# A graph layer on one core: one gathered tile in every eleventh group is fetched row by row from SyncE's queue

## The edit

`ROW_GROUPS` are the groups 13, 24, 35, ..., 112, ten in all. In these GpSimd gathers five tiles instead of six. The 128 rows of the sixth are fetched into `row_tile` (two deep) by 128 plain copies of one row each, issued by SyncE. It reads the row numbers from `row_ids` in SBUF into registers, four at a time, and issues twelve rows in each group's turn, 1280 in all. TensorE adds that tile with a matmul of its own, after a wait for its 128 copies. To make room in SBUF, `dst_g` now lies in the memory of `w_raw`, and its load is issued after the stores of `proj` instead of before them. SyncE also waits for the stores of `proj` to land before it goes on with the edge attributes of group 2.

```diff
+ROWS_A_GROUP = 12
+ROW_GROUPS = tuple(range(13, LATE - 1, 11))
+ROW_LOADS = 4
+
+def gathered_tiles(g):
+    return LAST_TILES if g == LAST else DMA_TILES - (g in ROW_GROUPS)
+
+def gathered_by(g):
+    return sum(gathered_tiles(n) for n in range(g % 2, g + 1, 2))
...
-        dst_g = sb("dst_g", [GROUPS, GROUP], i32)
+        row_ids = sb("row_ids", [1, len(ROW_GROUPS) * P], i32)
+        row_tile = sb("row_tile", [P, 2, F])
+        dst_g = w_raw[0:GROUPS, :].bitcast(i32)
...
             for s in range(2):
                 sp.dma_start(e_raw[:, s, :], edge_rows[s]).then_inc(edge_in[s], 16)
-            sp.dma_start(dst_g[:, :], dst_rows).then_inc(dstg_in, 16)
             sp.dma_start(dst_i[:, :], dst_cols).then_inc(dst_in, 16)
+            sp.dma_start(row_ids[:, :], src_rows).then_inc(row_ids_in, 16)
...
+            sp.wait_ge(w_resting, 1)
+            sp.dma_start(dst_g[:, :], dst_rows).then_inc(dstg_in, 16)
...
+            def load_rows(first):
+                for i in range(first, min(first + ROWS_A_GROUP, len(ROW_GROUPS) * P), ROW_LOADS):
+                    n = i // P
+                    if i % P == 0 and n >= 2:
+                        sp.wait_ge(z_ready, ROW_GROUPS[n - 2] + 1)
+                    _, ids = nc.values_load_multi_w_load_instructions(row_ids[0:1, i:i + ROW_LOADS], engines=[sp.engine],
+                                                                      min_val=0, max_val=NODES - 1,
+                                                                      skip_runtime_bounds_check_because="sources are nodes, as for the gathers")
+                    for j, row in enumerate(ids):
+                        p = (i + j) % P
+                        sp.dma_start(row_tile[p:p + 1, n % 2, :], proj[ds(row, 1), :]).then_inc(rows_in[n], 16)
+
             next_sources(2, 0)
+            sp.wait_ge(row_ids_in, 16)
+            sp.wait_ge(proj_out, 16 * CHUNKS)
             for g in range(2, GROUPS):
                 load_edges(g, g % 2)
                 if g + 1 <= LATE:
                     next_sources(g + 1, (g + 1) % 2)
+                load_rows((g - 2) * ROWS_A_GROUP)
...
-                for t in range(tiles):
+                for t in range(gathered_tiles(g)):
                     nc.gpsimd.indirect_dma_start(
...
-                pe.wait_ge(gathered[s], 16 * (DMA_TILES * (g // 2) + tiles))
+                tiles = gathered_tiles(g)
+                pe.wait_ge(gathered[s], 16 * gathered_by(g))
...
-                        last = nc.tensor.matmul(z_ps[s][:, lo:hi], ident[:, :], rows[:, lo:hi], start=False, stop=True)
+                        stop = lo == 0 or g not in ROW_GROUPS
+                        last = nc.tensor.matmul(z_ps[s][:, lo:hi], ident[:, :], rows[:, lo:hi], start=False, stop=stop)
+                if g in ROW_GROUPS:
+                    n = ROW_GROUPS.index(g)
+                    pe.wait_ge(rows_in[n], 16 * P)
+                    last = nc.tensor.matmul(z_ps[s][:, tiles * F:DMA_TILES * F], ident[:, :], row_tile[:, n % 2, :], start=False, stop=True)
```

More of the change, by code:

```diff
@@ L25 @@
 LATE, LAST = GROUPS - 2, GROUPS - 1
+ROWS_A_GROUP = 12
+ROW_GROUPS = tuple(range(13, LATE - 1, 11))
+ROW_LOADS = 4
+assert P % ROW_LOADS == 0 and ROWS_A_GROUP % ROW_LOADS == 0 and ROWS_A_GROUP * 11 >= P
+def gathered_tiles(g):
+    return LAST_TILES if g == LAST else DMA_TILES - (g in ROW_GROUPS)
+def gathered_by(g):
+    return sum(gathered_tiles(n) for n in range(g % 2, g + 1, 2))
 TILES = -(-NODES // P)
@@ L41, with build @@
 ID_BASE = 8192
-def build(nc, x, src_cols, src_last, dst_cols, dst_rows, edge_rows, split_signs, w1a, w1b_rows, w2a, w2b, b2, proj, src_narrow, out):
+def build(nc, x, src_cols, src_rows, src_last, dst_cols, dst_rows, edge_rows, split_signs, w1a, w1b_rows, w2a, w2b, b2, proj, src_narrow, out):
     import concourse.bass as bass
@@ L149, in build @@
         parts0, parts1, parts2 = sem("parts0"), sem("parts1"), sem("parts2")
+        row_ids_in = sem("row_ids_in")
+        rows_in = [sem(f"rows_in{n}") for n in range(len(ROW_GROUPS))]
         gathered = [sem("gathered0"), sem("gathered1")]
@@ L267, in _, with gather @@
             pool.wait_ge(proj_out, 16 * CHUNKS)
-            def gather(g, s, tiles=DMA_TILES):
+            def gather(g, s):
                 if g >= 2:
                     pool.wait_ge(z_ready, g - 1)
-                for t in range(tiles):
+                for t in range(gathered_tiles(g)):
                     nc.gpsimd.indirect_dma_start(
@@ L275, in gather @@
                         bass.IndirectOffsetOnAxis(ap=src_sb[:, g * TPG + t:g * TPG + t + 1], axis=0)).then_inc(gathered[s], 16)
-            for g in range(LAST):
+            for g in range(GROUPS):
                 gather(g, g % 2)
-            gather(LAST, LAST % 2, LAST_TILES)
             pool.wait_ge(b2_in, 16)
@@ L653, in pick, with add_gathered @@
                 last.then_inc(picked, 1)
-            def add_gathered(g, s, tiles=DMA_TILES):
-                pe.wait_ge(gathered[s], 16 * (DMA_TILES * (g // 2) + tiles))
+            def add_gathered(g, s):
+                tiles = gathered_tiles(g)
+                pe.wait_ge(gathered[s], 16 * gathered_by(g))
                 rows = ring[:, s].rearrange("p t f -> p (t f)")
@@ L752, in _ @@
             last.then_inc(degree_ps, 1)
-            add_gathered(LAST, LAST % 2, LAST_TILES)
+            add_gathered(LAST, LAST % 2)
             for g, tiles in ((LATE, TPG), (LAST, LAST_TILES)):
@@ L793 @@
         "src_cols": np.ascontiguousarray(src_pad.reshape(-1, P).T),
+        "src_rows": np.concatenate([src_pad.reshape(-1, P)[g * TPG + DMA_TILES - 1] for g in ROW_GROUPS]).reshape(1, -1),
         "src_last": np.ascontiguousarray(src_pad[:GROUPS * GROUP].reshape(GROUPS, TPG, P)[:, DMA_TILES:].reshape(GROUPS, PICKED * P)),
```

## The computation

```python
h = jnp.maximum(_layernorm(x, axis=-1), 0.0)              # x: 3125 x 128
m = jnp.concatenate([h[src], edge_w], axis=1)             # 103125 edges, sorted by dst; edge_w has 3 columns
t = jax.nn.leaky_relu(m @ W1.T, negative_slope=0.01)
s = jax.ops.segment_sum(t, dst, num_segments=n_nodes)
deg = jax.ops.segment_sum(jnp.ones((dst.shape[0],)), dst, num_segments=n_nodes)
h_N = s / jnp.maximum(deg, 1.0)[:, None]
out = x + jax.nn.relu(jnp.concatenate([h, h_N], axis=1) @ W2.T + b2)
```

## Where the time went without the edit

| what | value |
|---|---|
| median of three runs | 948.1 us (947.11 to 949.31) |
| profiled execution, its own time | 945.76 us |
| its span | 943.9 us |
| TensorE matmul busy | 833.9 us (88%) |
| TensorE weight load busy | 715.0 us (76%) |
| VectorE busy | 773.5 us (82%) |
| GpSimd busy | 701.0 us (74%) |
| ScalarE busy | 136.9 us (14%) |
| mean granted TensorE clock | 0.986 |
| packets of the transfers, bytes | 66416, 65.96 MB |

### Profiler output for the unedited kernel

The page is one execution under the profiler, slowest core; times in us unless marked ns, Lnnn a source line. Parts: engine busy times, 40 slices in busy tenths (PEclk is TensorE's granted clock), DMA queues, the critical chain, the costliest instruction groups (busy, mean ns, idle before and its releaser), DMA issues.

```text
span 943.9 us, 30622 instructions
## 1 busy us (share of the span) xinstructions
PE 833.9 (88%) x12742; PEld 715.0 (76%) x12742; DVE 773.5 (82%) x1151; ACT 136.9 (14%) x175; POOL 701.0 (74%) x717
## 2 busy tenths in 40 slices
PE   4699899999999889899899899899999999899994
PEld 3577777778787777778787787777777778777784
DVE  7888788888888888888788788888888888788865
ACT  3511111111111111111111111111111111111122
POOL 3777777777777777777777777777777777777774
PEclk9889999999999999999999999999999999999997
DMA  6422222222222222222222222222222222222212
GB/s 162 116 65 68 68 65 68 66 67 72 68 66 67 67 65 68 67 66 67 65 70 68 65 68 66 66 66 68 68 66 69 70 67 68 66 67 66 67 36 69
DMA packets 66416, 65.96 MB, mean 70 GB/s; under 512 B 29996, under 2 KB 54690, under 8 KB 66244
## 3 DMA queue, kind: packets, MB, share of 16 engines
q0 software_dynamic: 22112, 45.33, 18.2%
q1 hardware_dynamic: 43436, 17.90, 7.2%
q10 hardware_dynamic: 696, 0.26, 0.1%
HBM read 60.17 MB, written 3.27 MB: 67 GB/s over the span
## 4 chain that ended last, share of the span: by engine, by line
POOL 70%; issue 23%; DVE 2%; PE 2%; DMA 1%; SPq 0%; ACT 0%; DVEq 0%; POOLq 0%
POOL ring L273 70%; DVE norm L374 1%; DMA last_i<-src_last 1%; PE ps L651 0%; PE ps L763 0%; DVE u_sb L603 0%; POOL norm L189 0%; DVE t_rest L493 0%; PE ps L662 0%; SPq L201 0%; DVE stats L380 0%; PE ps L671 0%; DVE t_low L496 0%; DMA ring<-proj,src_sb 0%; PE ps L688 0%
## 5 line engine op out<-in xcount | busy, mean ns | idle before, releaser
L273 POOL DMA_INDIRECT ring<-proj,src_sb x691 | 670.4, 970 | 210.9 <-issue 210.9
L651 PEld LDWEIGHTS ps<-p_parts,hot_t 128*128 128x128 bf16 x8625 | 492.9, 98 | 23.9 <-issue 0.6
L651 PE MATMUL ps<-p_parts,hot_t 128*128 128x128 bf16 x8625 | 502.1, 219 | 0.0
L662 PE MATMUL ps<-ring,ident 128*128 128x512 f32 x462 | 180.7, 514 | 77.8 <-DMA ring<-proj,src_sb 77.6
L490 DVE TENSOR_TENSOR t_sb<-ps,low_sb 128x896 f32<-128x896 f32 x116 | 125.8, 1085 | 142.5 <-ACT low_sb L342 95.9
L342 ACT ACTIVATE low_sb<-ps 128x896 f32<-128x896 f32 x116 | 105.8, 912 | 768.8 <-PE ps L662 768.8
L440 DVE TENSOR_TENSOR hot_t<-ps,node_of 128x3200 bf16<-128x3200 int16 x114 | 208.0, 1824 | 3.9
L662 PEld LDWEIGHTS ps<-ring,ident 128*128 128x128 f32 x462 | 78.7, 190 | 152.8 <-DMA ring<-proj,src_sb 92.2
L493 DVE TENSOR_TENSOR t_rest<-t_sb 128x896 f32<-128x896 f32 x116 | 126.7, 1092 | 0.1
L496 DVE TENSOR_TENSOR t_low<-t_rest 128x896 bf16<-128x896 f32 x116 | 126.0, 1086 | 0.1
L688 PE MATMUL ps<-hot,t_sb 128*128 128x64 bf16 x806 | 83.3, 194 | 2.1 <-DVE t_low L496 2.1
(11 more groups left out here) (57 smaller groups left out, 230.5 us busy)
## 6 DMA issues: line engine op xcount, KB each, us to landing
ring<-proj,src_sb POOLq DMA_INDIRECT x691
e_raw<-edge_rows SPq DMA_DIRECT2D x116, 63.0 KB
src_all<-src_narrow SPq DMA_DIRECT2D x115, 32.0 KB
proj<-p_sb SPq DMA_DIRECT2D x5, 320.0 KB, 3.8
out<-norm SPq DMA_DIRECT2D x6, 256.0 KB
x_sb<-x SPq DMA_DIRECT2D x4, 320.0 KB, 4.5
w_raw<-w1b_rows SPq DMA_DIRECT2D x1, 441.0 KB
src_sb<-src_cols SPq DMA_DIRECT2D x1, 413.0 KB, 8.1
```

Source lines behind the costliest of these rows:

```text
L273: nc.gpsimd.indirect_dma_start(ring[:, s, t, :], None, proj, bass.IndirectOffsetOnAxis(ap=src_sb[:, g * TPG + t:g * TPG + t + 1], axis=0)) ...
L651: last = nc.tensor.matmul(z_ps[s][:, DMA_TILES * F:TPG * F], hot_t[:, g % HOTS, c, :], p_parts[:, c, part, :], start=False, stop=False)
L662: last = nc.tensor.matmul(z_ps[s][:, lo:hi], ident[:, :], rows[:, lo:hi], start=False, stop=True)
```

## Measured

Run time went up by 1.6%.

The changed kernel takes 963.6 us (median of four runs, 961.42 to 963.82), against 948.7 us before (median of four): 1.0157 times as long, 95% interval 1.014 to 1.0174. It is slower by about 15 us. The profiled execution has a span of 961.9 us, against 943.9 us. The forecast was 935.8 us.

A forecast was written before the change was run, and what follows sets the result against it. The prediction took GpSimd's gathers to bound the kernel: 948.1 us, minus 12.8 for ten gathers, plus 0.5 for slower catching up and more traffic, gives 935.8 us, range 934.0 to 943.0 us.

The forecast's parts named there:

- GpSimd bounds the kernel at 1.275 us a gather: GpSimd's 691 gathers and the pauses after them make up nearly the whole chain of waits, 881.3 us, 1.275 us each.
- Twelve more issues at 0.32 to 0.42 us, and about 2 us left for the registers: SyncE's queue: twelve rows cost 3.8 to 5.0 us, together 4.6 to 5.8 of 7.65 us, leaving about 2 us.
- I think it fits: SyncE's queue: reading twelve row numbers and forming addresses fits in the about 2 us left of a group's 7.65 us.
- The strongest way to the other side: SyncE: at 0.6 us a row its group takes 7.94 us, over GpSimd's 7.65, giving about 979 us; chance of slower 0.19.
- Ten gathers give back 12.8 us, and little of it is lost in the following groups: GpSimd: ten gathers removed at 1.275 us each save 12.8 us; TensorE catches up in following groups' idle time.
- A third matmul of 0.3 us inside TensorE's idle time: TensorE, shortened groups: the third, narrower matmul takes 0.3 us, inside the 0.5 to 0.7 us of idle time.
- the later load of `dst_g` costs nothing: Start of kernel: dst_g, issued after the projection's stores end at 27.2 us, lands before VectorE reads it at 39.0 us.

## Review

### Why the prediction was wrong

**The main cause** is the time that SyncE needs for what it issues in a group, its turn. Reading a row number into a register, forming the address and issuing one row costs 0.57 us, so twelve rows and the two transfers of a group need at least 7.53 us and 7.75 us on average, where a group took 7.66 us before. The edge attributes leave behind the twelve rows and VectorE waits for them, 120.0 us in all. With the single-row copies replaced by one transfer per tile and all else kept the kernel took 947.5 us, so the row work costs 16 us of 963.6. With the same 1280 copies but row numbers known to the program it took 950.3 us, so most of it is the time in SyncE's instruction stream, not the transfers. With the rows as in the change but the edge attributes issued from ScalarE's queue it took 948.8 us.

The lost time reaches the end of the kernel through GpSimd. A gather that starts early in `t_rest`, the second of three VectorE operations in a group that split the activations, is held up until 0.82 us after it, and with VectorE late 71 gathers are, where 42 are in the kernel with one transfer per tile. Between the profiles of these two, GpSimd's gathers differ by 12.3 us and its idle time by 3.8 us, together 16.1 of the 16.5 us between the spans. That VectorE's lateness puts the gathers there is read from the traces; no run moved VectorE alone.

**The second cause** is that ten gathers fewer were worth almost nothing: 947.5 us for the kernel with one transfer per tile, against 948.9 us for the kernel before, measured beside it.

Point by point:

- *GpSimd bounds the kernel at 1.275 us a gather.* Right for the kernel before. Even with ten gathers fewer and no row work, the 32 us behind the last gather were the same, and its last gather ended at 913.1 us instead of 911.7.
- *Twelve more issues at 0.32 to 0.42 us, and about 2 us left for the registers; "I think it fits".* This step failed. The issue was overestimated, 0.23 us, and the reading and register work, for which the forecast had no row, underestimated: three reads of 0.56 us, and about 0.18 us of steps between one row and the next, together 4.1 us where about 2 us had been left. The sum is 6.8 us for twelve rows, where 6.9 us were free in a mean group and 6.75 us in an undisturbed one of 7.49 us. Nothing was left for the turns that ran longer than the shortest.
- *The strongest way to the other side: 0.6 us a row, 979 us.* This way happened, but not by its sum: with 0.57 us a row the same sum gives 12 x 0.57 + 0.74 = 7.58 us, still under 7.65. What passed the period was the mean turn of 7.75 us, as many turns ran longer than the shortest. The measured intervals, few waits of SyncE included, give 107 x (7.82 - 7.66) = 17 us over before; the kernel became 15 us slower. It had been given too small a chance.
- *Ten gathers give back 12.8 us, and little of it is lost in the following groups.* This step failed too. In the kernel without the row work GpSimd's gathers were 7.5 us longer than 681 gathers at the price of before, and its idle time was 6.7 us longer. The price of a gather is not a constant: one that starts between 0.05 and 0.9 us into `t_rest` is longer than the usual 0.944 us and ends about 0.82 us after it. With ten groups shortened 42 gathers did so instead of 31, and that is nearly all of the 7.5 us. The longer idle time is three pauses, which the kernel before hasn't and whose cause is open. With twenty gathers fewer, and one transfer per tile, the kernel took 933.1 us, so the second ten had their full price and the loss didn't grow with the count.
- *A third matmul of 0.3 us inside TensorE's idle time, and the later load of `dst_g` costs nothing.* Nothing speaks against either. The new matmul is two instructions of 0.275 us in a group. In the kernel that kept both and left out the row work, GpSimd never waited for TensorE and began its first gather at 30.6 us, where it was 30.9 us before; VectorE read `dst_g` in the changed kernel at 39.5 us, instead of 39.0 us. The loss of the second cause lies between GpSimd's first and last gather.

The Trainium skill, "DMA: Bandwidth & Descriptors", section "Latency and other measured facts", puts the floor of a load into registers at about 600 ns. The trace of the changed kernel has 556 ns in the middle, near it, but 461 ns at the least, which is under that floor; the measurement decides. By the Trainium skill's figure the three reads would have been estimated at 1.8 us, nearly all of the 2 us left.

The Trainium skill, "SBUF — State Buffer", section "Who interferes with whom", says that a VectorE instruction with two inputs in SBUF contends with a GpSimd instruction that reads SBUF, and calls the pair of ports that the two engines share an exclusive lock. The traces agree. `t_rest` and `t_low` have both inputs in SBUF, and in the kernel before each of the 32 gathers that start 0.07 to 0.88 us into one of them ends 0.81 to 0.83 us after it; the one among them that meets `t_low` takes 1.82 us. `t_sb` is as long, 1.09 us, but has one input in PSUM, and the 29 gathers that start 0.08 to 0.89 us into it take 0.94 to 0.95 us. A gather reads its row numbers from SBUF. No run changed where an input lies, so the port itself is argued and not shown.

Also open: whether SyncE's late turns cost through their mean length or through the order of the queue, since moving the edge attributes changed both; and what the three pauses are.

### What to carry to other kernels

An idle sequencer is not free: price a moved transfer in its new queue with everything that its instructions need, register reads and address arithmetic first (here 0.57 us a row, of which 0.23 us was the issue), and compare the turn with the period, with a margin for turns that run long. Ask next what stands behind it in that queue; here a load that once left 9.4 us ahead of its use left 2.3 us ahead. And a gather taken from the engine that sets the pace is worth its price only if the others keep the same place against it; leave it out alone and look, before building its replacement.

### What the runs showed of the hardware that was not expected

- A row number in a register costs more than issuing the transfer that it steers: of the 0.57 us of a row 0.23 us is the issue. A read of four takes 0.56 us and a row follows a row after 0.41 us, against 0.30 us a row (3.55 us for twelve) with fixed addresses.
- A gather of GpSimd takes 0.94 us or, when it starts early in VectorE's `t_rest`, up to 1.87 us, and then ends 0.81 to 0.83 us after `t_rest` does. `t_low`, which like `t_rest` has both inputs in SBUF, does the same (1.82 us); `t_sb`, with one input in PSUM, doesn't. In the kernel that kept all 691 gathers beside SyncE's rows this came to about the whole loss: 18.3 us more busy time of GpSimd, 17.1 us more span, no pause in it.
- In five kernels with 681 gathers GpSimd pauses for 2.1 to 4.6 us before the second gather of groups 37, 74 and 93, a gather with no wait of its own; in the two with 691 gathers no pause is over 0.4 us. In the four of them where SyncE doesn't set the pace, 11 of the 12 pauses end 0.16 to 0.17 us after ScalarE begins on the group before, that is, once TensorE has added it. A memset in each place of a missing gather didn't move them; with 671 gathers they stand elsewhere. The cause is open.
